# A token tail in quarters, and an earlier rest sum and C22 sum in each chunk's first pair: transformer layer on one Trainium2 core

### What does this kernel compute?

```python
x = _layernorm(x + _L0_attn_ref(x, ...), axis=-1)          # x: (2, 1024, 1024) f32
# _L0_ffn_ref, INTER = 2752
xf = x / 128.0
gate = jnp.einsum('bsh,ih->bsi', xf, w_gate)
up = jnp.einsum('bsh,ih->bsi', xf, w_up)
inter = jax.nn.silu(gate) * up
inter_q = jnp.trunc(jnp.clip(inter * 128.0, -128.0, 127.0)).astype(jnp.int8)
down = jnp.einsum('bsi,hi->bsh', inter_q.astype(jnp.float32), w_down)
out = jnp.trunc(jnp.clip(down * 128.0, -128.0, 127.0)).astype(jnp.int8)
x = _layernorm(x + out, axis=-1)
```

### What does the change do?

In the last chunk the second half of the last down product is finished in two quarters of 256 tokens. Truncation, transposes, the addition to y, statistics, root and scaling are each done by quarter, interleaved on VectorE, and each engine of VectorE and ScalarE normalises one tile of 128 tokens of each quarter. In each chunk's first pair only parts 0 and 1 of s4 are split ahead of the rest sum, parts 2 and 3 after t3 is made; the C22 sum of pair 0 goes ahead of pair 1's b11 split and its differences t1 and t2.

```diff
+QT = HT // 2
@@ sync, store_half
+                if half == 1 and chunk == FCHUNKS - 1:
+                    by_act, place = n % 2, n // 2
@@ scalar
+            def quantise_quarter(q):
+                act.wait_ge(piece_done[1], (chunk + 1) * KT)
+                cols = slice(HT + q * QT, HT + (q + 1) * QT)
+                nc.scalar.activation(mag[:, cols], down_ps[1][:, cols], ACT.Abs, scale=128.0
+                                     ).then_inc(half_mag_ready, 1)
+                nc.scalar.activation(sign[:, cols], down_ps[1][:, cols], ACT.Sign).then_inc(half_sign_ready, 1)
+            def finish_quarter(q):
+                tiles = slice(HK + 2 * q, HK + 2 * q + 2)
+                act.wait_ge(moments_ready, chunk * FT + HK + 2 * q + 2)
+                nc.scalar.activation(root[:, tiles], moments[:, tiles, 1], ACT.Sqrt, bias=eps[:]
+                                     ).then_inc(root_ready, 1)
+            def norm_row(q):
+                t = HK + 2 * q + 1
+                act.wait_ge(rstd_ready, 2 * (2 * chunk + 1 + q) + 2)
+                nc.scalar.activation(y[1][:, 2 * q + 1, :], y[1][:, 2 * q + 1, :], ACT.Identity,
+                                     bias=shift[:, t:t + 1], scale=rstd[:, t:t + 1]).then_inc(normed[1], 1)
...
-            quantise_half(1)
             if not last:
+                quantise_half(1)
                 cast_x(chunk + 1, "s3", range(HK))
-            if last:
+            else:
+                for q in range(2):
+                    quantise_quarter(q)
                 norm_rows(act, chunk, 0)
-                take_root(act, chunk, 1)
-                norm_rows(act, chunk, 1)
+                finish_quarter(0)
+                norm_row(0)
+                finish_quarter(1)
+                norm_row(1)
@@ vector, first pair of a chunk
-            split_x(chunk, "s4", range(HK))
+            split_x(chunk, "s4", (0, 1))
             sum_rest(chunk)
             make_t(chunk, first(0), "t3")
+            split_x(chunk, "s4", (2, 3))
             split_w(chunk, first(0), "t3")
             split_w(chunk, first(0), "b22")
             make_t(chunk, first(0), "t4")
             multiply_rest(chunk)
             split_w(chunk, first(0), "t4")
+            sum_second_up(chunk, first(0))
             split_w(chunk, first(1), "b11")
             make_t(chunk, first(1), "t1")
             make_t(chunk, first(1), "t2")
-            sum_second_up(chunk, first(0))
             split_w(chunk, first(1), "t1")
             split_w(chunk, first(1), "t2")
             sum_first_up(chunk, first(0))
@@ vector, tail (begin_truncation: the first two steps of truncate_columns, end_truncation: the last two)
+            def count_quarter(q):
+                count = 2 * chunk + 1 + q
+                c = slice((KT - 1) * P, KT * P)
+                rows = slice(2 * q, 2 * q + 2)
+                dve.wait_ge(half_turned, count + 1)
+                nc.vector.scalar_tensor_tensor(y[1][:, rows, c], quant_ps[:, HK + 2 * q:HK + 2 * q + 2, :], 127.0,
+                                               y[1][:, rows, c], ALU.min, ALU.add).then_inc(half_added, 1)
+                dve.wait_ge(half_added, count + 1)
+                for n in range(2 * q, 2 * q + 2):
+                    last_count = nc.vector.bn_stats(stats[:, HK + n, KT - 1, :], y[1][:, n, c])
+                last_count.then_inc(counted, 1)
+                dve.wait_ge(counted, chunk * (WHOLE + 2) + WHOLE + q + 2)
+                for t in range(HK + 2 * q, HK + 2 * q + 2):
+                    nc.vector.bn_aggr(moments[:, t, :], stats[:, t, :, :]).then_inc(moments_ready, 1)
+            def scale_quarter(q):
+                count = 2 * chunk + 1 + q
+                t = HK + 2 * q
+                tiles = slice(t, t + 2)
+                dve.wait_ge(root_ready, count + 1)
+                nc.vector.reciprocal(rstd[:, tiles], root[:, tiles]).then_inc(rstd_ready, 1)
+                dve.wait_ge(rstd_ready, 2 * count + 1)
+                nc.vector.scalar_tensor_tensor(shift[:, tiles], moments[:, tiles, 0], -1.0, rstd[:, tiles],
+                                               ALU.mult, ALU.mult).then_inc(rstd_ready, 1)
+                nc.vector.tensor_scalar(y[1][:, 2 * q, :], y[1][:, 2 * q, :], moments[:, t, 0:1], rstd[:, t:t + 1],
+                                        ALU.subtract, ALU.mult).then_inc(normed[0], 1)
...
-            truncate_half(1)
-            if last:
-                finish_half(dve, chunk, 1)
+            if not last:
+                truncate_half(1)
+            else:
+                counts = (half_mag_ready, half_sign_ready, half_step)
+                quarters = [(slice(HT + q * QT, HT + (q + 1) * QT), 2 * chunk + 1 + q) for q in range(2)]
+                (first_cols, first_count), (next_cols, next_count) = quarters
+                begin_truncation(first_cols, first_count + 1, counts, first_count * TRUNC_STEPS)
+                end_truncation(first_cols, first_count + 1, counts, first_count * TRUNC_STEPS)
+                begin_truncation(next_cols, next_count + 1, counts, next_count * TRUNC_STEPS)
+                count_quarter(0)
+                end_truncation(next_cols, next_count + 1, counts, next_count * TRUNC_STEPS)
+                scale_quarter(0)
+                count_quarter(1)
+                scale_quarter(1)
@@ tensor: turn_quarter is turn_half over the two 128-token tiles of a quarter
             if last_chunk:
-                turn_half(chunk, 1)
+                for q in range(2):
+                    turn_quarter(chunk, q)
```

More of the change, by code:

```diff
@@ L1271, in store_half @@
             for n in range(HK):
-                t, by_act = half * HK + n, n // 2
-                sp.wait_ge(normed[by_act], chunk * HK + 2 * half + n % 2 + 1)
+                t, by_act, place = half * HK + n, n // 2, n % 2
+                if half == 1 and chunk == FCHUNKS - 1:
+                    by_act, place = n % 2, n // 2
+                sp.wait_ge(normed[by_act], chunk * HK + 2 * half + place + 1)
                 row = chunk * FCH + t * P
@@ L2024, in truncate_columns, with begin_truncation @@
             def truncate_columns(cols, mag_at, sign_at, counts, at_step):
+                begin_truncation(cols, mag_at, counts, at_step)
+                end_truncation(cols, sign_at, counts, at_step)
+            def begin_truncation(cols, mag_at, counts, at_step):
                 mag_sem, sign_sem, step_sem = counts
@@ L2032, in truncate_columns, with end_truncation @@
                                                ALU.is_gt).then_inc(step_sem, 1)
+            def end_truncation(cols, sign_at, counts, at_step):
+                mag_sem, sign_sem, step_sem = counts
                 dve.wait_ge(step_sem, at_step + 2)
@@ L2231, in turn_half, with turn_quarter @@
             last.then_inc(half_turned, 1)
+        def turn_quarter(chunk, q):
+            count = 2 * chunk + 1 + q
+            pe.wait_ge(half_step, (count + 1) * TRUNC_STEPS)
+            pe.wait_ge(added, (chunk + 1) * WHOLE * 2)
+            for t in range(HK + 2 * q, HK + 2 * q + 2):
+                last = nc.tensor.transpose(quant_ps[:, t, :], near[:, t * P:(t + 1) * P], ident_bf[:])
+            last.then_inc(half_turned, 1)
         def turn_quant(chunk, j):
```

### What does the profiler show before the change?

How to read it: one execution, slowest core, us unless ns; L and a number is a source line. 1 busy time by engine, 2 the same in 40 slices (tenths; PEclk the granted TensorE clock), 3 DMA queues, 4 the chain that set the end, 5 groups by cost and what they waited for, 6 DMA issues and landing times.

```text
span 1989.9 us, 28858 instructions
## 1 busy us (share of the span) xinstructions
PE 1948.1 (98%) x10376; PEld 1588.4 (80%) x10376; DVE 1358.8 (68%) x1879; ACT 974.7 (49%) x1278; POOL 166.2 (8%) x92
## 2 busy tenths in 40 slices
PE   8999999999999999999999999999999999999997
PEld 6878888888877777788888888888788888888885
DVE  3234676676679976887777777566987777776455
ACT  4335666666667742644444445223654544445222
POOL 0001111112123322000000002000000000002000
PEclk9999999999999999999999999999999999999998
DMA  6458457657667468311111113654331111104222
GB/s 203 142 174 280 126 170 240 195 181 229 182 218 242 159 173 293 116 64 61 45 63 42 63 42 108 216 165 157 127 106 42 63 42 63 48 37 172 73 72 86
DMA packets 210002, 262.63 MB, mean 132 GB/s; under 512 B 106640, under 2 KB 164112, under 8 KB 205968
## 3 DMA queue, kind: packets, MB, share of 16 engines
q1 hardware_dynamic: 209936, 261.76, 40.9%
HBM read 198.82 MB, written 62.91 MB: 132 GB/s over the span
## 4 chain that ended last, share of the span: by engine, by line
PE 87%; DVE 5%; SPq 2%; ACT 2%; DMA 2%; issue 1%; ACTq 0%; DVEq 0%
PE bank L2161 37%; PE tile_ps L882 25%; PE bank L2202 16%; PE proj_ps L937 4%; PE pv_ps L905 1%; PE scores_ps L894 1%; PE bank L1197 1%; SPq L1217 1%; DVE s_lo L1735 1%; SPq L412 1%; DMA w_raw<-in_w_qkv 1%; DMA o_raw<-o_scratch 0%; DVE t_lo L1735 0%; DVE x_lo L730 0%; PE turn_ps L949 0%
## 5 line engine op out<-in xcount | busy, mean ns | idle before, releaser
L882 PE MATMUL tile_ps<-x_hi,w_hi 128*128 128x512 f32 x768 | 302.8, 394 | 9.5 <-DVE x_lo L730 9.3
L882 PE MATMUL tile_ps<-x_lo,w_hi 128*128 128x512 f32 x768 | 300.1, 391 | 0.0
L882 PE MATMUL tile_ps<-x_hi,w_lo 128*128 128x512 f32 x768 | 299.8, 390 | 0.0
L735 DVE TENSOR_TENSOR w_lo<-w_raw,w_hi 128x1024 fp32r<-128x1024 f32 x96 | 127.5, 1328 | 229.7 <-ACT w_hi L584 228.0
L2202 PE MATMUL bank<-inner,down_hi 128*128 128x512 f32 x704 | 226.8, 394 | 1.4 <-DVE down_lo L1735 1.4
L2202 PE MATMUL bank<-inner,down_lo 128*128 128x512 f32 x672 | 215.3, 392 | 0.0
L2161 PE MATMUL bank<-s_hi,t_hi 128*128 128x512 f32 x504 | 199.4, 396 | 3.3 <-issue 2.8
L2161 PE MATMUL bank<-s_hi,t_lo 128*128 128x512 f32 x504 | 198.3, 393 | 0.0
L2161 PE MATMUL bank<-s_lo,t_hi 128*128 128x512 f32 x504 | 196.7, 390 | 0.0
L882 PEld LDWEIGHTS tile_ps<-x_hi,w_hi 128*128 128x128 f32 x768 | 144.8, 189 | 44.5 <-DVE w_lo L735 7.7
L882 PEld LDWEIGHTS tile_ps<-x_hi,w_lo 128*128 128x128 f32 x768 | 144.8, 189 | 30.5
(11 more groups left out here) (175 smaller groups left out, 3724.7 us busy)
## 6 DMA issues: line engine op xcount, KB each, us to landing
w_raw<-in_w_qkv SPq DMA_DIRECT2D x96, 512.0 KB, 3.8
pair_raw<-in_w_gu SPq DMA_DIRECT2D x84, 512.0 KB, 4.3
qkv_scratch<-stage SPq DMA_DIRECT2D x96, 256.0 KB, 3.0
down_raw<-in_w_d SPq DMA_DIRECT2D x32, 704.0 KB, 4.2
q_in<-qkv_scratch SPq DMA_DIRECT2D x8, 1024.0 KB, 6.6
k_in<-qkv_scratch SPq DMA_DIRECT2D x8, 1024.0 KB, 8.4
v_in<-qkv_scratch SPq DMA_DIRECT2D x8, 1024.0 KB, 11.2
o_scratch<-o_out SPq DMA_DIRECT2D x16, 512.0 KB, 7.7
```

What stands on the lines that cost most here:

```text
L735: nc.vector.tensor_tensor(w_lo[s][:], w_raw[s][:], w_hi[s][:].bitcast(F32), ALU.subtract).then_inc(w_ready[s], 1)
L882: last = nc.tensor.matmul(tile_ps[s][:], w[s][:, k, :], x[:, k, :], start=(k == 0 and n == 0), stop=(k == KT - 1 and n == 2))
```

### How fast was the old version?

| what | value |
|---|---|
| time, median of 3 runs | 1988.29 us (1986.73 to 1989.67) |
| the profiled execution: time / span | 1991.66 us / 1989.9 us |
| TensorE busy (PE) | 1948.1 us, 98% of the span |
| VectorE (DVE), ScalarE (ACT) busy | 1358.8 us (68%), 974.7 us (49%) |
| granted TensorE clock, mean | 0.996 |
| chunk 0, first pairs, 805 to 860 us: TensorE idle, by what ended it | "issue" 1.3 us (once), VectorE's C22 sum L1856 0.6 us (once) |
| chunk 1, first pairs, 1388 to 1455 us: the same | "issue" 2.8 us (once), L1856 0.4 us (once), ScalarE's copy L1497 0.4 us (once) |
| tail: last down matmul ends / last row operation ends / span ends | 1975.04 / 1984.49 / 1989.9 us |

### What was expected?

TensorE was taken to set the time outside the first pairs and the tail; 1.6 us there plus 1.3 us in the tail made 2.9 us (0.15%), giving 1985.4 us, range 1983.6 to 1987.3.

### Did it help?

The edit hardly moved the run time (-0.17%).

The changed kernel took 1985.97 us (median of 20 runs, 1982.84 to 1989.35) against 1989.4 us (20 runs of the kernel before, 1985.48 to 1993.54): ratio 0.9983, 95% interval 0.9977 to 0.9989, that is 3.4 us less (2.2 to 4.6).

The account below looks back on a forecast made before the run.

Parts of the forecast that it names:

- first pairs: First pairs of both chunks: the rest sum's earlier start counts; net 0.6 us and 1.0 us won, together 1.6 us.
- tail: End of the kernel: stores set the end; with quarters only two of four remain late, 1.3 us won.
- earlier C22 sum: First pairs: closes TensorE's gap ahead of t4, removes no VectorE work, leaves t2's split waiting about 0.2 us.
- earlier rest sum: First pairs: two of s4's splits go behind the rest sum, which starts 0.8 us (chunk 0) and 1.2 us (chunk 1) earlier.

### Why was the prediction right, and which term was mis-sized?

The forecast was 2.9 us less, 1.6 in the first pairs and 1.3 in the tail. Measured were 3.4 us in the times (ratio 0.9983, 0.9977 to 0.9989) and 3.19 us in the changed stretches of the two traces. The forecast time, 1985.4 us, was counted from 1988.3 us, the median of three runs of the kernel before; twenty runs gave 1989.4. That the measured 1985.97 us comes so near is in part luck: the start was taken too low and the saving too small.

**Main cause.** Half of the saving (1.59 us, net of what the earlier C22 sum costs) comes from the earlier rest sum, VectorE's sum of the left-over features, in the two first pairs; half (1.60 us) from the tail in quarters, and there mostly from two stores going out early. Putting two of s4's four splits behind the rest sum, alone, shortened the two first pairs by 0.85 and 1.19 us. The quarters alone shortened the tail from 14.84 to 13.19 us.

**First pairs: the step held.** The chain read from the profile was: rest sum on VectorE, then silu, casts and copies on ScalarE, then the b22 split for which VectorE sat idle 1.7 us, then VectorE without a pause until TensorE waits for pair 1's C22 sum. By it the rest sum's earlier start was forecast to give 0.8 us in chunk 0, where the rest product ends too late to use all 1.2 us, and 1.2 us in chunk 1; alone it gave the 0.85 and 1.19 us above. Net of the earlier C22 sum 0.6 and 1.0 us were forecast; with the whole change 0.63 and 0.96 us were measured.

**The earlier C22 sum pays nothing, as forecast.** C22 is the up result of the chunk's second 512 tokens. Its earlier sum removes TensorE's gap of 1.3 us ahead of pair 0's product t4, the most visible idle time in chunk 0's first pairs. Alone it lengthened the first pairs by 0.22 and 0.25 us, since t2's split then waits for its cast, and TensorE's listed waits in chunk 0 still added up to 1.9 us, most of it now in pair 1. So this part of the change is a loss: the later splits alone gave 2.04 us in the first pairs, the whole change 1.59. The three parts add up: 2.04 - 0.47 + 1.65 for the tail is 3.22 us, against 3.19 with the whole change. The later splits and the quarters without the earlier C22 sum were not run together.

TensorE was not what decided in the first pairs. In the profiled run of the kernel before its granted clock was down to 0.53 in chunk 1's first pair, and t3's 12 matmuls took 4.4 us instead of 2.8. In a second execution with the same first pairs (only the last four stores were cut to half) the clock stayed at 1.00; the stretch to pair 1's C22 sum took 36.48 us at the lowered clock and 36.50 us without it.

**Tail: right mechanism, term too small.** The step was that the end is set by a block of four stores of 512 KB, which with quarters becomes two early and two late ones. It was sized at 1.3 us and measured 1.6. The forecast said that the last tile would be normalised no earlier than before, and put the second quarter's stores at 9.9 us behind the first reading of the last down result; the last row ended 0.13 us earlier (9.30 against 9.43 us), and these stores began at about 9.6 us, some 0.3 us sooner than worked out. The rest of the 1.60 us lies behind the last row, from which the span went on for 5.4 us before and 3.9 us after. That stores carry most of this is shown by halving them: with the last four stores cut to half their bytes the two tails were 12.61 and 12.02 us, 0.6 us apart instead of 1.6, and 0.2 us of these 0.6 is a slower transpose in one of the two executions.

In the kernel before the last four stores moved 390 to 437 GB/s in their full slices. The Trainium skill, page "Perfetto Trace Analysis", section "Engine Utilization" (Roofline), gives about 435 GB/s for the 16 DMA engines of a core that is alone: by it these four stores could hardly go faster, only earlier. The trace agrees: its fastest slice, 437 GB/s, is within half a percent of that.

**The size in the times.** The first pairs' part shows in the times: with the two splits moved alone the ratio was 0.9988 (0.9979 to 0.9997). With the tail in quarters alone the times gave 0.9998 (0.9988 to 1.0007) where the trace gave 1.65 us (0.9992). The times cannot confirm a part of this size; its attribution rests on the traces.

### What carries over to other kernels?

Where an engine at 98% shows a gap, follow what it waits for next as well: if another engine works on without a pause until that next wait, closing the gap only moves it. Here closing it even cost 0.2 us in each chunk, which only a run of that step alone brought out. Move work from ahead of a cross-engine chain into an idle stretch of the same engine. In a tail, look at which bytes are still to be stored when the last row is done, and let the earlier tiles' stores go out while the later ones are computed, even if the last row comes no sooner.

### What did the runs show of the hardware?

TensorE's clock in chunk 1's first pair. Kernel before, busy time and granted clock of TensorE from 1415.7 to 1419.3 us (stretch, length, busy and count, clock, DMA share, GB/s):

```profile
1415.70:1419.30 3.60, 3.60 (x10) 0.53 0.00 0
```

After a gap of 2.76 us and three more matmuls at full speed it fell to about half, that is 1.2 instead of 2.4 GHz, and came back within about 4 us; the Trainium skill, page "TensorE: Matmul & The Clock Gate", section "Part 1: The HAM clock gate", tells of these two levels, and the trace agrees. But in the execution of the kernel before with its last four stores halved, the same program up to its last stores, the clock stayed at 1.00 after a gap of 2.77 us; so it did with the tail alone changed (2.72 us) and with C22 alone moved (2.75 us). The gap's length alone did not decide, and one trace's lowered clock is no property of the kernel. In the tail of the kernel before with halved stores the four transposes ran at a clock of 0.50 and took 0.61 us, in the full kernel before at 1.00 and 0.40 us, after the same idle time of 3.19 us. That is 0.2 us on the path, and not a matter of the change.
